# Cross-attention and a two-expert feed-forward layer: tokens sorted by expert on the chip, instead of both experts for every token

## The edit

All of x and of the context is held in SBUF, and attention is done for five batches of tiles (2, 2, 4, 4, 4). For each batch the gate's sign gives a flag for each token; matmuls against matrices of ones give each flag its rank among the tokens so far. Tokens of expert 0 are written to the front of a buffer in device memory, tokens of expert 1 to its end, by indirect DMAs from GpSimd with the row's norm values, gate value and token number beside it. Eight slots of 256 rows are read back from that buffer. Seven of them hold one expert alone: a count that each engine reads into a register says which expert and from which end. ScalarE copies that expert's first weights and biases to a fixed place; TensorE reads its second weights at an address that the register gives. The hidden value of such a slot is max(gelu(h + b0), h + b1), in which the bias of the expert that isn't chosen is hugely negative. The eighth slot goes through both experts. So nine passes of 48 product matmuls are made, with two more matmuls in each pass that add the output bias. Results go out by indirect DMAs, to the rows that the token numbers name. The core of the diff, added lines alone; the functions removed are those shown above.

```diff
+ATT = [Att(a, t0, n) for a, (t0, n) in enumerate([(0, 2), (2, 2), (4, 4), (8, 4), (12, 4)])]
 ...
+def att_of_slot(s):
+    return next(A for A in ATT if A.end * P >= min(TOK, (s + 2) * GROUP))
 def xattn_ffn(nc, x, ctx, ctx_t, mask, gate_w, w_in, b_in, w_out, b_out, out):
     x_tok = x.rearrange("(g t p) d -> g p t d", t=TILES, p=P)
 ...
+        class Choice:
+            def __init__(self, eng):
+                self.eng, self.zeros_taken, self.seen, self.full = eng, 0, None, None
+            def take(self, s):
+                A = att_of_slot(s)
+                if self.seen is not A:
+                    self.eng.wait_ge(count_done, A.a + 1)
+                    ones = self.eng.value_load(count[0:1, A.a:A.a + 1], min_val=0, max_val=A.end * P)
+                    self.full = self.eng.snap((A.end * P - ones) >> 8, min_val=0, max_val=A.end * P // GROUP)
+                    self.seen = A
+                expert = self.eng.snap(self.full <= self.zeros_taken, min_val=0, max_val=1)
+                start = self.zeros_taken * GROUP + expert * ((SLOTS - 1 - s) * GROUP)
+                self.zeros_taken = self.eng.snap(self.zeros_taken + 1 - expert, min_val=0, max_val=s + 1)
+                return expert, start
 ...
+            def reload(s):
+                if s < SLOTS - 1:
+                    expert, start = choice.take(s)
+                else:
+                    start = choice.zeros_taken * GROUP
+                for A in ATT[:att_of_slot(s).a + 1]:
+                    sp.wait_ge(scattered[A.a], 16 * A.n)
+                if s >= 3:
+                    sp.wait_ge(out_done, s - 2)
+                    sp.wait_ge(stored[(s - 3) % 2], 32 * ((s - 3) // 2 + 1))
+                start = sp.snap(start, min_val=0, max_val=TOK - GROUP)
+                sp.dma_start(slot_rows[:, s % 3],
+                             routed[bass.ds(start, GROUP), :].rearrange("(t p) d -> p t d", p=P)
+                             ).then_inc(reloaded[s % 3], 16)
 ...
+            def scatter(A):
+                pool.wait_ge(rstd2_done, A.a + 1)
+                pool.wait_ge(place_done, A.a + 1)
+                pool.wait_ge(ids_ready, 1)
+                for t in A.tiles:
+                    pool.indirect_dma_start(routed, bass.IndirectOffsetOnAxis(ap=place[:, t:t + 1], axis=0),
+                                            rows[:, t], None).then_inc(scattered[A.a], 16)
 ...
+            def send(s, tiles=range(TILES)):
+                for t in tiles:
+                    pool.wait_ge(out_done, s + 1 if s < SLOTS - 1 else s + 1 + t)
+                    ids = slot_rows[:, s % 3, t, IDENT:IDENT + 1].bitcast(I32)
+                    pool.indirect_dma_start(out, bass.IndirectOffsetOnAxis(ap=ids, axis=0),
+                                            out_sb[:, s % 2, t], None).then_inc(stored[s % 2], 16)
 ...
+            first_norm(ATT[0])
+            pool.wait_ge(ones_ready, 1)
+            pool.affine_select(out=before_me[:, :], in_=ones_bf[:, :], compare_op=ALU.is_gt, fill=0.0, base=0,
+                               pattern=[[1, P]], channel_multiplier=-1).then_inc(before_ready, 1)
+            pool.iota(tok_no[:, :], [[P, NT]], base=0, channel_multiplier=1, allow_small_or_imprecise_dtypes=True
+                      ).then_inc(tok_ready, 1)
+            pool.iota(rows[:, :, IDENT].bitcast(I32), [[P, NT]], base=0, channel_multiplier=1).then_inc(ids_ready, 1)
+            first_norm(ATT[1])
+            second_scale(ATT[0])
+            wi_low(0)
+            scatter(ATT[0])
+            first_norm(ATT[2])
+            wi_low(1)
+            second_scale(ATT[1])
+            scatter(ATT[1])
+            wo_low(0)
+            wo_low(1)
+            second_norm(0)
+            first_norm(ATT[3])
+            second_scale(ATT[2])
+            scatter(ATT[2])
+            send(0)
+            second_norm(1)
+            second_norm(2)
+            first_norm(ATT[4])
+            send(1)
+            second_scale(ATT[3])
+            scatter(ATT[3])
+            send(2)
+            second_norm(3)
+            second_norm(4)
+            send(3)
+            second_scale(ATT[4])
+            scatter(ATT[4])
 ...
+            def select(u):
+                if u == 0:
+                    act.wait_ge(wi_lo_done, E)
+                    act.wait_ge(bias_ready, 2)
+                else:
+                    act.wait_ge(wi_lo_done, E)
+                expert, start = choice.take(u)
+                if u >= 2:
+                    act.wait_ge(first_done, 2 * (u - 1))
+                    act.wait_ge(curve_done, 2 * (u - 1))
+                    act.wait_ge(hid_done, 2 * (u - 1))
+                act.copy(bias_sel[:, u % 2:u % 2 + 1], act_bias[:, bass.ds(expert, 1)])
+                act.copy(wi_sel[:, u % 2:u % 2 + 1], wi_all[:, bass.ds(expert, 1)].bitcast(F32)
+                         ).then_inc(select_done, 1)
 ...
+            def merge(u, q):
+                n = 2 * u + q
+                dve.wait_ge(curve_done, n + 1)
+                if u:
+                    dve.wait_ge(hid_hi_done, n - 1)
+                    dve.wait_ge(hid_lo_done, n - 1)
+                for c in range(2):
+                    k = EC + 2 * q + c
+                    last = dve.scalar_tensor_tensor(out=hid[:, q, c], in0=ps_hid[q][:, c * GROUP:(c + 1) * GROUP],
+                                                    scalar=bias_sel[:, u % 2, k:k + 1], in1=curve[:, q, c],
+                                                    op0=ALU.add, op1=ALU.max)
+                last.then_inc(hid_done, 1)
 ...
+            def first_product(u, q):
+                n, s = 2 * u + q, min(u, SLOTS - 1)
+                if u < SLOTS - 1:
+                    pe.wait_ge(select_done, u + 1)
+                if u:
+                    pe.wait_ge(curve_done, n - 1)
+                    pe.wait_ge(hid_done, min(n - 1, 2 * (SLOTS - 1)))
+                pe.wait_ge(x2t_hi_done, s + 1)
+                def weight(part, k, c):
+                    cols = slice((2 * q + c) * P, (2 * q + c + 1) * P)
+                    if u < SLOTS - 1:
+                        return wi_sel[:, u % 2, part, k, cols]
+                    return wi_all[:, u - (SLOTS - 1), part, k, cols]
+                def dst(c):
+                    return ps_hid[q][:, c * GROUP:(c + 1) * GROUP]
 ...
+            turn_x2n(0, 2)
+            first_product(0, 0)
+            rank(ATT[2], 1)
+            first_product(0, 1)
+            turn_xn(ATT[3])
+            second_product(0, 0)
+            scores(ATT[3])
+            second_product(0, 1)
+            turn_probs(ATT[3])
+            readout(ATT[3])
+            turn_x2n(1, 3)
+            first_product(1, 0)
+            turn_x2n(2, 3)
+            first_product(1, 1)
+            second_product(1, 0)
+            first_product(2, 0)
+            second_product(1, 1)
+            rank(ATT[3], 3)
+            turn_xn(ATT[4])
+            first_product(2, 1)
+            scores(ATT[4])
+            second_product(2, 0)
+            turn_probs(ATT[4])
+            readout(ATT[4])
+            second_product(2, 1)
```

More of the change, by code:

```diff
@@ L104, in xattn_ffn @@
[L104 to L116, removed]
@@ L219, in xattn_ffn, with turn_bank @@
         second_done = sem("second_done")
+        chosen_done = sem("chosen_done")
+        part_done = sem("part_done")
+        out_done = sem("out_done")
         block = stack.enter_context(nc.Block())
[L223 to L233, removed]
+        def turn_bank(A, t):
+            return ps_a[0 if A.n == 2 else (t - A.t0) // 2]
@@ new lines, in _ @@
+            load_x(0)
+            load_ctx_t(0)
+            load_x(1)
+            load_ctx(0)
+            load_ctx_t(1)
+            load_ctx(1)
+            sp.dma_start(wi[:, :, :], w_in).then_inc(wi_loaded, 16)
+            load_x(2)
+            load_x(3)
+            sp.dma_start(wo[:, :, :], w_out).then_inc(wo_loaded, 16)
+            for g in (2, 3):
+                load_ctx_t(g)
+                load_ctx(g)
+            for g in range(4, GROUPS):
+                load_x(g)
+                load_ctx_t(g)
+                load_ctx(g)
@@ L470, in body @@
[L470 to L486 removed]
+            choice = Choice(act)
@@ new lines, in keep_xn_t, with exps @@
+            def keep_xn_t(A):
+                for j in range(A.n // 2):
+                    act.wait_ge(xn_turned, A.t0 + 2 * j + 2)
+                    last = act.copy(xn_t[:, 2 * j:2 * j + 2], turn_bank(A, A.t0 + 2 * j)[:, :])
+                last.then_inc(xn_t_done, 1)
+            def exps(A):
+                act.wait_ge(max_done, A.a + 1)
+                for t in A.tiles:
+                    j = t - A.t0
+                    last = act.activation(probs[:, j], ps_score[:, j * S:(j + 1) * S], ACT.Exp,
+                                          bias=minus_max[:, t:t + 1], accum_out=row_sum[:, t:t + 1])
+                last.then_inc(exps_done, 1)
@@ new lines, in _ @@
+            add_up(ATT[2])
+            keep_xn_t(ATT[3])
+            exps(ATT[3])
```

(231 more changed lines are left out.)

1081 lines of the change are left out of this document (460 added, 621 removed).

## What the kernel has to compute

```
h = layernorm(x)
scores = where(mask, h @ ctx.T / sqrt(256), -1e30)
x = x + softmax(scores) @ ctx                     # per sequence
h = layernorm(x)
top = argmax(softmax(h @ Wg.T))                   # 0 or 1 for each token
out0 = gelu(h @ W0a.T + b0a) @ W0b.T + b0b        # 256 -> 512 -> 256, exact gelu
out1 = relu(h @ W1a.T + b1a) @ W1b.T + b1b
x = x + where(top == 0, out0, out1)
```

## Baseline

| what | value |
|---|---|
| median of three runs | 132.93 us |
| span of the profiled execution | 131.6 us |
| TensorE matmul busy | 123.2 us, 94% |
| VectorE busy | 96.2 us, 73% |
| ScalarE busy | 82.6 us, 63% |
| GpSimd busy | 81.9 us, 62% |
| the chain that ended last, TensorE's share | 66% |
| mean granted TensorE clock | 0.961 |

### Profiler output for the unedited kernel

How to read it: one execution, slowest core, us unless ns; L and a number is a source line. 1 busy time by engine, 2 the same in 40 slices (tenths; PEclk the granted TensorE clock), 3 DMA queues, 4 the chain that set the end, 5 groups by cost and what they waited for, 6 DMA issues and landing times.

```text
span 131.6 us, 3287 instructions
## 1 busy us (share of the span) xinstructions
PE 123.2 (94%) x1116; PEld 115.2 (88%) x1116; DVE 96.2 (73%) x277; ACT 82.6 (63%) x167; POOL 81.9 (62%) x133
## 2 busy tenths in 40 slices
PE   7773989989999999999999999999999999999991
PEld 7752868979898999999899989998999899999991
DVE  1639899999993998478974997298839865973342
ACT  3112846989764994679467956697749774644530
POOL 2205934999999939971989089916894608887000
PEclk9997557999999999999999999999999999999999
DMA  2789991340005500460037002510020002000202
GB/s 82 239 304 338 340 210 48 107 135 5 0 7 159 162 0 2 128 196 0 0 80 239 0 0 80 173 66 0 5 80 0 0 0 74 10 0 0 84 1 80
DMA packets 7723, 11.30 MB, mean 86 GB/s; under 512 B 800, under 2 KB 5024, under 8 KB 7584
## 3 DMA queue, kind: packets, MB, share of 16 engines
q1 hardware_dynamic: 7712, 11.15, 27.3%
HBM read 9.05 MB, written 2.10 MB: 85 GB/s over the span
## 4 chain that ended last, share of the span: by engine, by line
PE 66%; POOL 12%; DVE 8%; issue 5%; DMA 4%; SPq 2%; ACT 0%; POOLq 0%; DVEq 0%
PE ps_hid L775 10%; PE ps_y L825 9%; PE ps_y L818 9%; PE ps_y L816 9%; PE ps_hid L783 9%; PE ps_hid L777 9%; DMA x_sb<-x 4%; PE ps_read L749 3%; POOL bias L336 2%; PE ps_read L740 2%; DVE stats L493 2%; PE ps_score L721 2%; POOL x2n L328 2%; DVE wi_lo L609 2%; POOL bias L338 1%
## 5 line engine op out<-in xcount | busy, mean ns | idle before, releaser
L429 ACT ACTIVATE hid<-ps_hid,b_in_sb 128x256 f32<-128x256 f32 x64 | 26.8, 470 | 20.0 <-PE ps_hid L783 18.0
L775 PE MATMUL ps_hid<-x2t_hi,wi_hi 128*128 128x256 f32 x128 | 34.9, 305 | 0.0
L579 DVE TENSOR_TENSOR hid_lo<-hid,hid_hi 128x512 fp32r<-128x512 f32 x32 | 24.0, 751 | 11.8 <-ACT hid_hi L434 11.2
L777 PE MATMUL ps_hid<-x2t_hi,wi_lo 128*128 128x256 f32 x128 | 32.6, 286 | 0.0
L816 PE MATMUL ps_y<-wo_hi,hid_hi 128*128 128x256 f32 x124 | 30.8, 282 | 0.0
L818 PE MATMUL ps_y<-wo_lo,hid_hi 128*128 128x256 f32 x124 | 30.7, 281 | 0.0
L775 PEld LDWEIGHTS ps_hid<-x2t_hi,wi_hi 128*128 128x128 f32 x128 | 24.8, 194 | 3.0 <-issue 2.9
L777 PEld LDWEIGHTS ps_hid<-x2t_hi,wi_lo 128*128 128x128 f32 x128 | 25.0, 195 | 0.0
L816 PEld LDWEIGHTS ps_y<-wo_hi,hid_hi 128*128 128x128 f32 x124 | 23.5, 190 | 0.0
L818 PEld LDWEIGHTS ps_y<-wo_lo,hid_hi 128*128 128x128 f32 x124 | 23.4, 189 | 0.0
L783 PE MATMUL ps_hid<-x2t_lo,wi_hi 128*128 128x256 f32 x128 | 21.1, 288 | 0.0
(11 more groups left out here) (78 smaller groups left out, 215.0 us busy)
## 6 DMA issues: line engine op xcount, KB each, us to landing
ctx_t_sb<-ctx_t SPq DMA_DIRECT2D x8, 256.0 KB, 3.4
ctx_sb<-ctx SPq DMA_DIRECT2D x8, 256.0 KB, 3.1
x_sb<-x SPq DMA_DIRECT2D x7, 256.0 KB, 2.8
out<-out_sb SPq DMA_DIRECT2D x7, 256.0 KB, 2.2
wi<-w_in SPq DMA_DIRECT2D x1, 1024.0 KB, 7.7
wo<-w_out SPq DMA_DIRECT2D x2, 512.0 KB, 8.7
x_sb<-x SPq DMA_DIRECT2D x2, 128.0 KB, 2.2
gate_rows<-gate_w SPq DMA_DIRECT2D x1, 256.0 KB, 5.6
```

The lines of the kernel that those rows point to most:

```text
L429: last = act.activation(hid[:, q % 2, c], ps_hid[q % 2][:, c * GROUP:(c + 1) * GROUP], ACT.Gelu if chunk < FC // E else ACT.Relu, bias=b_i ...
L579: dve.tensor_tensor(hid_lo[:, q], hid[:, q % 2], hid_hi[:, q].bitcast(F32), ALU.subtract).then_inc(hid_lo_done, 1)
L775: pe.matmul(dst(c), wi_hi[:, k, cols(c)], hi, start=(c == 0 and k == 0), stop=False, skip_group_check=True)
L777: pe.matmul(dst(c), wi_lo[:, k, cols(c)], hi, start=False, stop=False, skip_group_check=True)
```

## Measured

New time over old: 1.4007, so slower.

The changed kernel takes 185.24 us (median of four runs, 184.33 to 186.16) beside 132.66 us for the kernel before (four runs): a ratio of 1.4007, 95% interval 1.3874 to 1.4141. It is 52.6 us slower. The profiled execution has a span of 183.3 us at a mean granted clock of 0.787 (0.961 before).

The account below looks back on a forecast made before the run. The prediction took TensorE to bound the kernel: first pass at about 38 us, passes and attention to near 102 us, 12 us of gaps and 2 us for the last scatter out gave 116 us, from 104 to 131.

Parts of the forecast that it names:

- The removal of matmuls: On TensorE: nine passes of 50 matmuls, 450 in place of 768, take 38 us off the engine that sets the end.
- 38 us to the first pass: Serial chain before the first pass, from attention of four tiles to normalise, carried by GpSimd: first pass at 38 us, not 18.
- 64 us of passes and attention: On TensorE after the first pass starts: 9 passes of 5.95 us and attention of eight tiles, 4 x 2.5 us, ending near 102 us.
- 12 us of gaps: Slots 1, 3 and 5 start late, as GpSimd scatters between sends and sends wait for finished slots: 4 us each.
- 2 us for the last rows: At the kernel's end, the last scatter out of finished rows adds 2 us.
- The strongest way to end slower: Gaps lower TensorE's granted clock; half the passes at 0.50 add 27 us, about 143 us; slower by over 2% had 0.12.
- its rival: The forecast's slower case, a lower granted clock caused by gaps: about 143 us; slower by over 2% had 0.12.
- The route through memory: Scatter to memory and reload before slots: about 2.2 us each way; no row priced an indirect DMA.
- between its sends: GpSimd must scatter the next four tiles between sends of finished rows; part of the 4 us for each of three gaps.
- the old chain of waits: In the kernel before, waits lie on TensorE's matmuls from 17.28 us to the end, so TensorE bounds it.

## Looking back

### Why the prediction was wrong: the next batch stood behind the last slot in program order

The main cause of the 52.6 us is program order across engines that each work in order. The attention statistics of the next batch stood on VectorE behind the hidden values of the slot before; GpSimd waited for them with a ready scatter behind that wait; and TensorE waited for GpSimd with ready second products behind that. Moving statistics, scales and scatters (and the norm of slot 7) forward on VectorE and GpSimd, with the same work, took the kernel from 185.24 to 155.15 us: 30.1 us, by far the larger gain of the two edits that kept the computation whole. The rest of the 52.6 us is not shown as one cause.

Point by point:

- The forecast was 116 us, from 104 to 131, with 0.80 on faster. It was the wrong direction. The removal of matmuls was right: 450 product and bias matmuls instead of 768, and four matmuls still take 0.48 us at full clock. In the changed kernel itself the first products of the last two passes begin at 163.53 and 169.48 us, 5.95 us apart, as forecast.
- The sum was 38 us to the first pass, 64 us of passes and attention, 12 us of gaps and 2 us for the last rows. Measured: 40 us until slot 0 is turned, 88.7 us of busy TensorE, 48.5 us of idle TensorE, and 6.1 us from there to the end.
- The first pass was put at 38 us; slot 0 was turned at 39.6 and multiplied from 41.5 us. That term was off by 3.5 us.
- The step that failed: "I estimate 4 us for each of the three gaps, 12 us", on top of 64 us of passes and attention without waits. TensorE was idle for 48.5 us, 35.1 us of them waiting for the norms that GpSimd makes. The estimate priced a gap as two GpSimd operations and two memory trips, as if the next batch were ready by then. It did not follow the program order of VectorE and GpSimd to see when the next batch could start at all. By its own terms a gap comes to 5.7 us (2 x 0.63 and 2 x 2.2), not 4, and the sum to 121 us; that slip is not what failed.
- The 64 us also took the full clock for granted. At a mean clock of 0.67 to 0.86 in the stretches after 40 us, matmuls took longer, and together with the overlap in which busy time is counted this makes the 88.7 us. The low clock followed from the waits: with the moves on VectorE and GpSimd the busy time fell by 8.0 us without an edit on TensorE. The strongest way to end slower was named as the clock, with 27 us; 358 small matmuls put into the waits raised the mean clock from 0.787 to 0.846 and saved 3.1 us. The forecast had the right side in its rival and the wrong mechanism.
- The route through memory (scatter and reload) was underpriced, yet it is the lesser part. From the first scatter of the third batch to the norm of slot 1 it took 10.9 us, two sends included. Without scatter and reload, each slot taking its rows in token order, the kernel took 176.83 us with the order as changed, 8.4 us less; with statistics and scatters moved forward the same gave 5.7 us (155.15 to 149.42 us), since other waits stood in the same places.
- The forecast did say that GpSimd must scatter "between its sends" (the indirect DMAs that write finished rows out), and that sends wait for finished slots. That was right and mis-sized. With scatter and reload left out and the statistics moved forward, putting the sends behind the norms of the next slots took the kernel from 149.42 to 134.15 us, 15.3 us. This was shown without the route only; with it, some of these sends lie under the memory trip, and their price there was not measured.
- With that and the passes joined across the borders of the batches, still without scatter and reload, it took 131.29 us beside 132.32 us for the kernel before, single runs that do not differ beyond the noise. So even then 318 fewer matmuls bought nothing that shows: the first pass starts some 15 us later than before (33 us against 18), and between 45 and 100 us TensorE waits 14.3 us for ScalarE.
- The forecast took the engine that bounded the old kernel for the one that would bound the new. It read the old chain of waits as matmuls from 17.28 us to the end; in the trace the chain lies mostly on VectorE and GpSimd from 18.0 to 42.8 us, and on TensorE only from there (TensorE was busy for 19.6 of the 20 us from 20 to 40 us all the same). The woven order of the old kernel kept TensorE fed after that, and the change replaced this order. That was the hidden assumption of the sum.

What stays open: how far the kernel with its route could come in the best order. 155.15 us is the best that was measured with the sorting in it.

### What to carry to other kernels

When a change cuts the work of the engine that bounds a kernel and adds a chain through the others, the sum over the bounding engine is only a floor. Take each engine's program in order, and ask of each wait what ready work stands behind it: here statistics whose input was long loaded stood behind a slot, a ready scatter behind a norm, and ready products behind a transpose. The sign in this profile is that no engine is full and that the engine named as releaser waits itself; then move the early steps of the next batch forward before blaming the new transfers or the clock.

### What the runs showed of the hardware

- An indirect DMA of one tile took GpSimd 1.04 us for a scatter (128 rows of 1040 bytes) and 1.01 us for a send (128 rows of 1024 bytes), mostly with 0.30 us before the next one, so that 32 of them come to an estimate of some 42 us of GpSimd (32 x 1.32); a scatter landed 2.7 us after its issue. The Trainium skill, in "DMA: Bandwidth & Descriptors", section "Anatomy of one DMA — SWDGE (gpsimd) path", gives about 2.0 us plus the bytes at 436 GB/s, for a DMA on this path, by which an estimate for 133 KB is 2.3 us; the trace's 2.7 us is near it.
- Second weights read at an address in a register did not slow the matmuls: their spacing stays 0.12 us at full clock. The copy of the chosen first weights took ScalarE 1.90 us in each of seven passes.
- TensorE's granted clock fell in its waits: from 130 to 140 us it was busy for 1.14 us, and the granted clock was 0.50, the level of 1.2 GHz. In the first product behind the 4.0 us wait that ended at 106.6 us, four matmuls took 0.87 us instead of 0.48.
